# One PSUM bank instead of two for the second half's queries in the first attention

**Profile.** One profiled execution on the slowest core, in us unless ns is written; L12 is line 12 of the kernel. 1 busy time (PEld: TensorE's weight loads), 2 busy tenths in 40 slices (PEclk: granted clock), 3 DMA queues, 4 the chain that ended last, 5 costly groups with the idle time before them and its releaser, 6 DMA issues.

```text
span 295.1 us, 6253 instructions
## 1 busy us (share of the span) xinstructions
PE 276.8 (94%) x2157; PEld 238.8 (81%) x2157; DVE 190.4 (65%) x605; ACT 161.0 (55%) x350; POOL 96.2 (33%) x144
## 2 busy tenths in 40 slices
PE   1999999799989999999999999999999999999996
PEld 0477876588878787888988898889779899999986
DVE  2798969578899998446767477637767532432106
ACT  2394339878867767332652544777336321666470
POOL 1168004558865444000571113100102710155520
PEclk9999999999999999999999999999999999999999
DMA  7792100079900000090000000000000158811132
GB/s 182 223 306 25 5 0 2 1 202 264 175 17 2 1 2 0 7 317 4 0 2 0 0 3 0 1 2 0 2 0 12 45 189 260 243 36 40 38 98 71
DMA packets 20430, 20.49 MB, mean 69 GB/s; under 512 B 2001, under 2 KB 14953, under 8 KB 20400
## 3 DMA queue, kind: packets, MB, share of 16 engines
q1 hardware_dynamic: 18992, 18.09, 22.2%
q0 software_dynamic: 1120, 1.88, 3.0%
q10 hardware_dynamic: 288, 0.13, 0.2%
HBM read 15.86 MB, written 4.24 MB: 68 GB/s over the span
## 4 chain that ended last, share of the span: by engine, by line
PE 69%; DVE 17%; issue 4%; POOL 4%; DMA 2%; ACT 2%; SPq 0%; DVEq 0%; POOLq 0%
PE bank L1257 12%; PE bank L1436 10%; PE bank L1230 7%; PE bank L1231 7%; PE bank L1232 7%; PE bank L1417 5%; PE bank L1424 5%; DVE xhat_sb L914 4%; PE bank L1215 3%; DVE sum_sb L851 3%; PE bank L1175 3%; POOL p_sb L649 2%; DMA ctx_tok_sb<-in_ctx 2%; PE bank L1186 2%; DVE negmax_sb L840 2%
## 5 line engine op out<-in xcount | busy, mean ns | idle before, releaser
L792 ACT ACTIVATE hT_sb<-bank,cols_sb 128x512 f32<-128x512 f32 x72 | 48.7, 688 | 57.9 <-PE bank L1232 57.4
L649 POOL TENSOR_TENSOR p_sb<-p_sb,recip_sb 128x480 f32<-128x480 f32 x32 | 31.6, 987 | 45.5 <-DVE recip_sb L854 45.5
L1152 DVE SCALAR_TENSOR_TENSOR x_sb<-bank,wts_sb,x_sb 128x128 f32<-128x128 f32 x96 | 27.1, 344 | 24.8 <-PE bank L1436 16.9
L1257 PEld LDWEIGHTS bank<-we_sb,hT_sb 128*128 128x128 f32 x320 | 37.3, 192 | 1.3 <-issue 0.5
L1257 PE MATMUL bank<-we_sb,hT_sb 128*128 128x128 f32 x320 | 38.0, 276 | 0.0
L701 POOL TENSOR_TENSOR rstd_sb<-veps_sb,minus_half_sb 128x4 f32<-128x4 f32 (+1 forms) x11 | 11.0, 998 | 64.3 <-DVE veps_sb L906 64.0
L1436 PE MATMUL bank<-w_sb,hT_sb 128*128 128x128 f32 x256 | 31.5, 276 | 0.0
L1436 PEld LDWEIGHTS bank<-w_sb,hT_sb 128*128 128x128 f32 x256 | 30.4, 192 | 1.2 <-issue 0.4
L802 ACT ACTIVATE p_sb<-bank,bias_t_sb 128x128 f32<-128x128 f32 x60 | 17.0, 369 | 16.4 <-PE bank L1417 16.4
L692 POOL DMA_INDIRECT ys_hbm<-w_kv_sb,targets_sb x15 | 14.4, 957 | 30.8 <-DVE w_kv_sb L823 30.5
L1186 PE MATMUL bank<-ident_sb,p_sb 128*120 128x128 f32 x128 | 19.7, 279 | 3.1 <-POOL p_sb L649 2.8
(11 more groups left out here) (215 smaller groups left out, 602.3 us busy)
## 6 DMA issues: line engine op xcount, KB each, us to landing
xs_hbm<-col_rows_sb SPq DMA_DIRECT2D x1, 2145.0 KB, 16.6
we_sb<-in_L_ffn_We SPq DMA_DIRECT2D x1, 2048.0 KB, 8.9
w_sb<-in_L_ffn_We SPq DMA_DIRECT2D x8, 256.0 KB, 3.3
w_after_sb<-in_L_ffn_We SPq DMA_DIRECT2D x7, 256.0 KB, 3.6
w_kv_sb<-in_L_xattn_w_kv SPq DMA_DIRECT2D x2, 512.0 KB, 6.7
w_sb<-in_L_ffn_w SPq DMA_DIRECT2D x1, 1024.0 KB, 10.8
w_kv_sb<-xs_hbm SPq DMA_DIRECT2D x15, 65.0 KB, 3.2
x_sb<-in_x SPq DMA_DIRECT2D x1, 512.0 KB, 7.2
```

What stands on the lines that cost most here:

```text
L649: nc.gpsimd.tensor_tensor(p0[j % 4], p0[j % 4], recip0[:, j % 2, :].unsqueeze(2) .broadcast_to([128, HG, SK]), ALU.mult).then_inc(probs_re ...
L792: nc.scalar.activation(hT[:, u % 2, c, :], ps(item)[:, :], ACT.Relu if n == 1 else ACT.Silu, bias=cols[:, col:col + 1]).then_inc(read(item ...
L1152: last = nc.vector.scalar_tensor_tensor(out=x[:, b, :], in0=ps(key)[:, C * i:C * (i + 1)], scalar=w, in1=x[:, b, :], op0=ALU.mult, op1=ALU ...
L1257: last = nc.tensor.matmul(ps(key)[:, C * i:C * (i + 1)], hT[:, unit_at[(n, p, e)] % 2, c, 128 * i:128 * (i + 1)], we2[:, e, c, :], start=( ...
```

**Timings so far.**

| | before |
|---|---|
| median of three runs | 296.71 us |
| profiled execution, its own time | 296.79 us |
| its span | 295.1 us |
| TensorE matmul (PE) busy | 276.8 us, 94% |
| VectorE (DVE) busy | 190.4 us, 65% |
| ScalarE (ACT) busy | 161.0 us, 55% |
| GpSimd (POOL) busy | 96.2 us, 33% |
| share of the chain that ended last: PE, DVE, ACT | 69%, 17%, 2% |

**Computes.**

```python
xn = _layernorm(x, ln_gamma, ln_beta)
q = (xn @ w_q).reshape(B, SQ, NUM_HEADS, DIM_HEAD)
kv = context @ w_kv
k, v = jnp.split(kv, 2, axis=-1)
...
scores = jnp.einsum('bqhd,bkhd->bhqk', q * SCALE, k)
attn = jax.nn.softmax(scores, axis=-1)
out = jnp.einsum('bhqk,bkhd->bqhd', attn, v).reshape(B, SQ, INNER)
out = out @ w_out + b_out
return out * jnp.tanh(gate[0])
```

**Change tried.**

```diff
         if item[0] in FILLS and 0 <= step < STEPS + LY - 1:
-            spare = (4, 6) if item[0] == "q0" else (0, 1) if item[0] == "up" else (6,)
+            spare = (6,) if item[0] == "q0" else (0, 1) if item[0] == "up" else (6,)
             plan(item, spare[turn % len(spare)])
             turn += 1
```

**Predicted.** The prediction took TensorE, busy for 94% of the span, to bound the kernel; 2.6 - 2.15 + 0.4 = 0.85 us late at step 8, lasting to the end, gave 297.6 us, range 296.8 to 298.3.

**Outcome.**

| | before | changed |
|---|---|---|
| median (8 runs each) | 296.76 us | 297.55 us |
| lowest to highest | 296.35 to 297.10 us | 296.83 to 297.95 us |
| profiled execution, its own time | 296.79 us | 297.39 us |
| its span | 295.1 us | 295.7 us |
| TensorE matmul busy | 276.8 us | 277.3 us |

What follows compares the result with a forecast made beforehand.

Steps and rivals of the forecast that it cites:

- early holds: TensorE's query products of steps 1 and 3 wait for ScalarE to empty bank 6: 2.6 us late in all.
- the strongest way to the other side: Early holds absorbed while TensorE waits for probabilities, removed waits count in part: 295.5 us; faster by over 0.2% given 0.08.
- removed waits: Queries of steps 5 and 7 no longer wait for ScalarE's copy of outputs from bank 4: 2.15 us gained.
- hold at step 6: Bank 6's previous queries queue on ScalarE behind two copies and four exponentials: an estimated 0.4 us hold.
- The free steps: Steps 4, 5 and 7 have other TensorE work in between and should find bank 6 free; no hold.
- It reaches the end: From step 8 every engine hangs on TensorE's order, so the 0.85 us delay there reaches the end.

**Why the kernel became slower, and the prediction came out close.**

**The main cause.** With the query products of all eight early steps in bank 6, each one must wait until ScalarE has moved the previous step's queries out of that bank, and ScalarE moves them only behind that step's exponentials, which themselves wait for VectorE. Such a wait of TensorE is called a hold here: it was 1.63 us at step 1 and 1.21 us at step 3. Measured from the first query matmul of step 0, the scores of step 4 came 2.66 us later than before. With bank 6 at steps 1 and 3 alone, and steps 5 and 7 left in bank 4, the kernel took 299.58 us against 296.81 before. That is the cost side of the change, and it outweighs the gain.

**The gain was real and was more than given back.** The prediction said that the queries of steps 5 and 7 no longer wait 1.07 and 1.08 us for ScalarE to copy the attention outputs out of bank 4. They did not wait any more: with bank 6 at steps 5 and 7 alone the kernel took 295.05 us, 1.8 us less than before. In the traces the two halves are +2.66 and -2.02 us at the scores of step 8; together +0.64, as the change as a whole shows there. The medians say +0.8 us (0.5 to 1.1).

**The early holds are not absorbed.** The prediction named as the strongest way to the other side that the early holds are absorbed, because TensorE waited for the probabilities then anyway. That wait, before the transposes of step 3, was 0.53 us and it did vanish under the hold, but it is small beside a hold of 1.63 us. When ScalarE moved the queries ahead of the exponentials, with all eight products still in bank 6, the holds fell to 0.69 and 0.25 us and the time to 295.32 us. So ScalarE's order makes most of the cost, 1.89 of the 2.66 us at the scores of step 4. The other 0.77 us stayed with one bank for all and the better order, and their cause is not shown.

**The sizes.** The prediction added up three terms for the delay at the scores of step 8: 2.6 us for the early holds, less 2.15 us for the removed waits, plus 0.4 us for a hold at step 6, 0.85 us in all. Measured there, it was 0.64. The first term measured 2.66; the prediction's own figures for it (scores of step 2 at 45.65, queries moved 3.66 later, against a start at 46.78 before) give 2.53 and not 2.6. The hold of step 6 was estimated too high: 0.26 and not 0.4 us. And the removed waits were worth 2.29 us, not the 2.15 that the idle brackets add up to. From the start of the outputs' products to the start of the queries it was 52.63 - 50.47 = 2.16 us at step 5 before and 54.10 - 53.08 = 1.02 after the change, 1.14 less, and at step 7 58.51 - 56.34 = 2.17 and 59.10 - 58.08 = 1.02, 1.15 less. The balance is 2.66 - 2.29 + 0.26 = 0.63. The last two sizes erred the same way, by 0.14 us each, so the forecast delay lay 0.2 us above the one in the trace. That the predicted 297.6 us lies only 0.05 us from the measured median of 297.55 us is therefore partly luck: 0.64 us on the median before would give 297.40, and the runs, from 296.83 to 297.95 us, cover both.

**The free steps.** The prediction held that steps 4, 5 and 7 have other work on TensorE in between and find bank 6 free. They did: at step 4 the queries began 0.41 us after the transposes, before the change (48.74 to 49.15) as after it (51.36 to 51.77), and at steps 5 and 7 1.02 us after the outputs' products.

**It reaches the end.** The prediction said that a delay at step 8 lasts to the end. The delay of 0.64 us at the scores of step 8 is 0.65 us at the routing transposes near 125 us, and the span ends 0.6 us later. In other plans the differences at step 8 persisted there too: -2.02 and -2.01 us with steps 5 and 7 alone in bank 6, +2.66 and +2.67 us with steps 1 and 3 alone. So what TensorE loses or gains in the early steps is still there behind the attention.

A rule that bears on this stands in the Trainium skill (Perfetto Trace Analysis, Optimizing Tensor Performance, Matmuls): independent matmul groups should rotate through different PSUM banks, so that emptying one overlaps the next. The traces agree for steps 1 and 3, where giving up the rotation cost 2.66 us, and not for steps 5 and 7, where the other bank was just filled with outputs and giving it up gained 2.02 us, the new hold of step 6 already taken off.

**What to carry to other kernels.**

Choose a bank for each product by when its last reader will be done, step by step: here bank 4 was the better one for the odd steps until the attention outputs began to use it at step 5, and bank 6 afterwards, and that split plan took 295.05 us where either rule for all steps took 296.8 or 297.6. When a bank is reused at once, look where in its engine's order the instruction that frees it stands; moving it ahead of the exponentials, all queries in bank 6, gave nearly as much here (295.32 us) as the better bank. The two together were not run. A hold early in a loop of engines is to be followed once around the loop: with the hold of step 1 in front of it the hold of step 3 was 1.21 us, and 0.58 us without it.

**What had not been expected of the hardware and its trace.**

- An idle bracket can undercount a wait. A wait shown as 1.07 us cost 1.14 us between starts, and a hold of 0.26 us had no bracket at all, since four transposes were shown as 0.65 us long where the next product can start 0.41 us after their start. Distances between starts, compared with the same pair where nothing waits, gave a sum that closed to 0.01 us.
- A query product that follows another without a break starts its second matmul 0.23 us after the first (43.03 to 43.26 us before the change); after a hold it is 0.34 us (44.77 to 45.11), and after scores, without a wait, 0.33 us (42.23 to 42.56 before the change). So in these traces a break in a run of equal matmuls, by a wait or by other work, costs 0.1 us besides.
- In the eight steps the third query matmul started 0.22 to 0.24 us after the second in every plan, and ScalarE's moves took 0.58 to 0.64 us: sharing one bank in turn cost waits, not slower instructions.
